# A third buffer for block outputs, and blocks of a routed feed-forward that two experts can share

### What does this kernel compute?

```python
x = x + linear_attention(layernorm_over_channels(x))     # 4 heads of 32, RMS norms
t = tokens(x)                                            # 16 * 1024 tokens of 128
xf = layernorm(t)
probs = softmax(xf @ gate_w + gate_b)                    # 8 experts
top2_vals, top2_idx = top_k(probs, 2)                    # their weights; all others are 0
for e in range(8):                                       # W1 128x256, W2 256x128
    y = gelu(xf @ W1[e] + b1[e]) @ W2[e] + b2[e]
    acc += cw[:, e] * y
x = from_tokens(t + acc)
```

### What does the change do?

There are three `rows_out` instead of two. A pair's rows are put into 20 blocks instead of 23. Nine of them are whole, with 256 rows of one expert as before; eleven are of two halves of 128 rows, and each half has an expert, a row position and a load of weights of its own. Rows beyond an expert's whole blocks lie in halves. A block of halves takes two row loads (64 KB each), two weight loads, four matmuls of 128 columns in the up product instead of two of 256, and four gelus of 128 columns instead of two of 256. The tail that is zeroed for each expert is 128 rows instead of 256. The plan is longer: 32 counted steps instead of 17, then the conversion of 64 x 128 row numbers with a comparison, and it is cut into six pieces that stand at separate places of VectorE's order. SyncE starts the zeroing once the first step of the plan is done, and waits for step 29 ahead of the pair's first load. Several slots and distances are moved by up to 3 units.

```diff
-BLOCKS = tuple(2 * TOK * size // ROWS + EXPERTS - 1 for size in GROUPS)
+WHOLE = tuple(-((EXPERTS * (ROWS - 1) - 2 * TOK * size) // ROWS) for size in GROUPS)
+SPLIT = tuple(-(-((2 * TOK * size - ROWS * whole + EXPERTS * (P - 1)) // P) // SUB)
+              for size, whole in zip(GROUPS, WHOLE))
+BLOCKS = tuple(whole + split for whole, split in zip(WHOLE, SPLIT))
...
-OUT_BUFS = 2
+IN_BUFS, OUT_BUFS = 2, 3
...
-UP, DOWN = 5.25, 10.5
-XT, GELU, TAKE_Y = 1, 1.5, 1.5
+UP, DOWN = 4.75, 10.25
+XT, GELU, TAKE_Y = 1, 1.5, 1.25
...
-SCALE, ADD, JOIN = 4, 6, 8.25
+SCALE, ADD, JOIN = 3.25, 6.75, 8
...
             def zero_tails(p):
-                sp.wait_ge(s_plan, PLAN * (p + 1))
+                sp.wait_ge(s_plan, PLAN * p + 1)
...
                 if j == 0:
                     for n in range(FIRST[p], FIRST[p] + GROUPS[p]):
                         sp.wait_ge(s_sent[n % 4], 256 * (n // 4 + 1))
                     sp.wait_ge(s_zeroed, 16 * EXPERTS * (p + 1))
+                    sp.wait_ge(s_plan, PLAN * p + 29)
...
+                else:
+                    parts = range(SUB * k, SUB * k + SUB)
+                    row = [rows_of(p, "part", PLAN_PART, i, SUB * SPLIT[p], REGION - P) for i in parts]
+                    expert = [rows_of(p, "part_e", PLAN_PART_E, i, SUB * SPLIT[p], (EXPERTS - 1) * P) for i in parts]
+                    wait(sp, s_bt, q - RING + 1)
+                    for i in range(SUB):
+                        sp.dma_start(xb[:, r, i, :], rows_in[p % IN_BUFS][bass.ds(row[i], P), :]).then_inc(s_xb[r], 16)
+                    wait(sp, s_yb, q - RING + 1)
+                    for i in range(SUB):
+                        sp.dma_start(wb[:, r, i, 0:B2_COL + CH],
+                                     experts[bass.ds(expert[i], P), 0:B2_COL + CH]).then_inc(s_wb[r], 16)
...
             def store_block(q):
                 p = group_of_block(q)
                 j, r = q - BLOCK0[p], q % RING
                 if j == 0 and p >= OUT_BUFS:
                     wait(sp, s_added, 2 * FIRST[p - OUT_BUFS + 1])
...
-                act.activation(hid[:, q % 2, k, :], h_ps[:, q % 2, k * ROWS:(k + 1) * ROWS], ACT.Gelu,
-                               bias=wb[:, q % RING, B1_COL + k:B1_COL + k + 1]).then_inc(s_gelu, 1)
+                parts, rows = PARTS[q], ROWS // PARTS[q]
+                for i in range(parts):
+                    last = act.activation(hid[:, q % 2, k, i * rows:(i + 1) * rows],
+                                          h_ps[:, q % 2, k * ROWS + i * rows:k * ROWS + (i + 1) * rows], ACT.Gelu,
+                                          bias=wb[:, q % RING, i, B1_COL + k:B1_COL + k + 1])
+                last.then_inc(s_gelu, 1)
...
                 for k in range(KT):
-                    last = pe.matmul(h_ps[:, q % 2, k * ROWS:(k + 1) * ROWS], wb[:, r, k * P:(k + 1) * P],
-                                     xt[:, q % 2, :], start=True, stop=True)
+                    for i in range(parts):
+                        last = pe.matmul(h_ps[:, q % 2, k * ROWS + i * rows:k * ROWS + (i + 1) * rows],
+                                         wb[:, r, i, k * P:(k + 1) * P], xt[:, q % 2, i * rows:(i + 1) * rows],
+                                         start=True, stop=True)
                 last.then_inc(s_up, 1)
```

More of the change, by code:

```diff
@@ L108, in fetch_slot, with kinds_of @@
     return turn if g == 0 else max(turn, fetch_slot(n - 1) + PERIOD)
+def kinds_of(g):
+    kinds, whole, split = [], 0, 0
+    for j in range(BLOCKS[g]):
+        if (j + 1) * WHOLE[g] >= (whole + 1) * BLOCKS[g]:
+            kinds.append((True, whole))
+            whole += 1
+        else:
+            kinds.append((False, split))
+            split += 1
+    return kinds
+KIND = [kind for g in range(len(GROUPS)) for kind in kinds_of(g)]
+PARTS = [1 if whole else SUB for whole, _ in KIND]
 BLOCK_SLOT = [block_slot(q) for q in range(ALL_BLOCKS)]
@@ L134, in uses_before, with parts_upto @@
     return (q - r + RING - 1) // RING
+def parts_upto(q):
+    return sum(PARTS[i] for i in range(q % RING, q + 1, RING))
 def build(nc, x, w_qkv, w_out, b_out, g_norm, g_out, gate_w, gate_b, w1, b1, w2, b2, out):
@@ L139, in build @@
     out_dram = out.rearrange("b c h w -> (b c) (h w)")
-    rows_in = [nc.dram_tensor(f"rows_in{i}", [REGION, CH], F32, kind="Internal").ap() for i in range(2)]
+    rows_in = [nc.dram_tensor(f"rows_in{i}", [REGION, CH], F32, kind="Internal").ap() for i in range(IN_BUFS)]
     rows_out = [nc.dram_tensor(f"rows_out{i}", [MAX_BLOCKS * ROWS, CH], F32, kind="Internal").ap() for i in range(OUT_BUFS)]
@@ L170, in build @@
         full = sb("full", [P, MOST])
+        part_i = sb("part_i", [P, MOST_P], I32)
+        part = sb("part", [P, MOST_P])
         upto_i = sb("upto_i", [P, EXPERTS, EXPERTS], I32)
         upto = sb("upto", [P, EXPERTS, EXPERTS])
-        block_i = sb("block_i", [P, MAX_BLOCKS], I32)
-        block_no = sb("block_no", [P, MAX_BLOCKS])
-        block_row = sb("block_row", [P, MAX_BLOCKS])
+        block_i = sb("block_i", [P, MAX_PARTS], I32)
+        block_no = sb("block_no", [P, MAX_PARTS])
+        whole_row = sb("whole_row", [P, MAX_WHOLE])
+        part_row = sb("part_row", [P, MAX_PARTS])
         g_norm_bc = sb("g_norm_bc", [P, P])
@@ L237, in build @@
         row_f = sb("row_f", [P, MAX_GROUP, 2, TILES])
-        tab = sb("tab", [P, 6, EXPERTS])
+        tab = sb("tab", [P, 12, EXPERTS])
+        bounds = sb("bounds", [P, EXPERTS + 1])
         tab_m = sb("tab_m", [P, EXPERTS, MOST])
[L240 to L245, removed]
+        tab_n = sb("tab_n", [P, EXPERTS, MOST_P])
+        tab_e = sb("tab_e", [P, 2, EXPERTS, EXPERTS])
+        tab_b = sb("tab_b", [P, 2, MAX_WHOLE, EXPERTS])
+        tab_c = sb("tab_c", [P, 2, MAX_PARTS, EXPERTS])
+        tab_s = sb("tab_s", [P, 4, MAX_PARTS])
+        moved = sb("moved", [P, 3, MAX_GROUP * 2 * TILES, EXPERTS])
+        moved_by = sb("moved_by", [P, 5, MAX_GROUP * 2 * TILES])
+        plan = sb("plan", [P, IN_BUFS, PLAN_LAST + EXPERTS], I32)
         xb = sb("xb", [P, RING, SUB, CH])
-        wb = sb("wb", [P, RING, WROW])
+        wb = sb("wb", [P, RING, SUB, WROW])
         xt = sb("xt", [P, 2, ROWS])
@@ L345, in zero_tails, with rows_of, load_block @@
             def zero_tails(p):
-                sp.wait_ge(s_plan, PLAN * (p + 1))
[L348 to L354, removed]
+                sp.wait_ge(s_plan, PLAN * p + 1)
+                wait(sp, s_bt, BLOCK0[p - IN_BUFS + 1] if p >= IN_BUFS else 0)
+                for row in values(plan[0:1, p % IN_BUFS, PLAN_LAST:PLAN_LAST + EXPERTS], EXPERTS, EXPERTS * CAP - P):
+                    sp.dma_start(rows_in[p % IN_BUFS][bass.ds(row, P), :], zeros[:, :]).then_inc(s_zeroed, 16)
+            def rows_of(p, name, first, i, count, top):
+                if i % VALUES == 0:
+                    some = min(VALUES, count - i)
+                    rows[name] = values(plan[0:1, p % IN_BUFS, first + i:first + i + some], some, top)
+                return rows[name][i % VALUES]
+            def load_block(q):
                 p = group_of_block(q)
                 j, r = q - BLOCK0[p], q % RING
+                whole, k = KIND[q]
                 if j == 0:
@@ L360, in load_block @@
                     sp.wait_ge(s_zeroed, 16 * EXPERTS * (p + 1))
+                    sp.wait_ge(s_plan, PLAN * p + 29)
                 if q == 0:
                     sp.wait_ge(s_experts, 16 * 5)
[L363 to L374, removed]
+                    sp.wait_ge(s_spare, 16 * IN_BUFS * SPARE)
@@ L401, in load_experts @@
                 sp.wait_ge(s_const, POOL_CONSTS)
[L402 to L405, removed]
+                for i in range(IN_BUFS):
+                    for j in range(SPARE):
+                        sp.dma_start(rows_in[i][EXPERTS * CAP + j * P:EXPERTS * CAP + (j + 1) * P, :],
+                                     zeros[:, :]).then_inc(s_spare, 16)
             wide = experts.rearrange("(e p) w -> e p w", p=P)
@@ L423, in _ @@
                     if g == BLOCK_SLOT[q] - 5:
-                        load_block(q, rows)
+                        load_block(q)
                     if g == BLOCK_SLOT[q] + DOWN + 4:
@@ L800, in attention @@
                     find_rows(n)
-                if g == at(n, DVE_SLOT["table"]) and n + 1 in FIRST + (BATCH,):
-                    make_plan(group_of(n))
+                if n + 1 in FIRST + (BATCH,):
+                    for i, step in enumerate((count_blocks, sum_blocks, share_blocks, place_blocks, write_plan, shift_rows)):
+                        if g == at(n, DVE_SLOT[f"table{i}"]):
+                            step(group_of(n))
             def stats1(base):
@@ L877, in find_rows @@
                 dve.tensor_copy(row_of[:, n % X1_RING, :, :], row_f[:, i, :, :]).then_inc(s_place, 1)
[L879 to L884, removed]
+            counts, full_of, part_of, full_upto, part_upto, taken, taken_before, from_row, part_gap, part_before, shift, \
```

(110 more changed lines are left out.)

111 lines of the change are left out of this document (61 added, 50 removed).

### What does the profiler show before the change?

How to read it: one execution, slowest core, us unless ns; L and a number is a source line. 1 busy time by engine, 2 the same in 40 slices (tenths; PEclk the granted TensorE clock), 3 DMA queues, 4 the chain that set the end, 5 groups by cost and what they waited for, 6 DMA issues and landing times. The chain is left out here.

```text
span 936.1 us, 15264 instructions
## 1 busy us (share of the span) xinstructions
PE 680.0 (73%) x3979; PEld 571.5 (61%) x3979; DVE 536.0 (57%) x1839; ACT 519.3 (55%) x1382; POOL 600.9 (64%) x602
## 2 busy tenths in 40 slices
PE   5564628788968797888888796979778877678700
PEld 3442427677757685767676685758576755667600
DVE  3586964757568565766666666757576555122211
ACT  1433326756656574747566575657484836356632
POOL 1107677161676777587876777677767777777274
PEclk9767769989979899888989797989998998999955
DMA  7300237566656768576767676756856687779522
GB/s 172 108 23 28 79 97 211 161 211 209 203 172 206 228 176 263 158 223 192 219 200 223 203 225 204 217 184 198 258 165 193 206 251 219 241 233 309 199 76 67
DMA packets 120862, 173.44 MB, mean 185 GB/s; under 512 B 20792, under 2 KB 82888, under 8 KB 120776
## 3 DMA queue, kind: packets, MB, share of 16 engines
q1 hardware_dynamic: 103352, 138.65, 48.1%
q0 software_dynamic: 16384, 33.59, 12.2%
q10 hardware_dynamic: 1040, 0.21, 0.1%
HBM read 112.86 MB, written 62.14 MB: 187 GB/s over the span
## 5 line engine op out<-in xcount | busy, mean ns | idle before, releaser
L484 POOL DMA_INDIRECT rows_in<-xf_tok,row_of x256 | 263.6, 1030 | 147.5 <-issue 75.6
L498 POOL DMA_INDIRECT y_rows<-rows_out,row_back x256 | 249.5, 975 | 94.8 <-issue 77.4
L1058 PE MATMUL y_ps<-wb,hid 128*128 128x128 f32 x1472 | 212.2, 290 | 79.3 <-DVE yb L932 61.5
L1058 PEld LDWEIGHTS y_ps<-wb,hid 128*128 128x128 f32 x1472 | 200.2, 204 | 106.4 <-issue 51.2
L1048 PE MATMUL h_ps<-xt,wb 128*128 128x256 f32 x736 | 211.9, 415 | 0.0
L594 ACT ACTIVATE hid<-h_ps,wb 128x256 f32<-128x256 f32 x368 | 158.8, 478 | 63.6 <-PE h_ps L1048 62.1
L932 DVE TENSOR_TENSOR yb<-y_ps,wb 128x256 f32<-128x256 f32 x184 | 77.0, 418 | 153.3 <-PE y_ps L1058 153.0
L1048 PEld LDWEIGHTS h_ps<-xt,wb 128*128 128x128 f32 x736 | 142.6, 212 | 21.4
L588 ACT ACTIVATE xt<-t_ps 128x256 f32<-128x256 f32 x184 | 71.4, 388 | 115.3 <-PE t_ps L1039 115.0
L581 ACT ACTIVATE y_rows<-y_rows,share 128x128 f32<-128x128 f32 x256 | 89.3, 407 | 69.6 <-DMA y_rows<-rows_out,row_back 69.3
L539 ACT ACTIVATE qkv<-ab,r 128x392 f32<-128x392 f32 x128 | 74.6, 588 | 82.8 <-PE ab L981 60.6
(11 more groups left out here) (165 smaller groups left out, 926.1 us busy)
## 6 DMA issues: line engine op xcount, KB each, us to landing
wb<-experts SPq DMA_DIRECT2D x184, 321.0 KB, 4.0
xb<-rows_in SPq DMA_DIRECT2D x184, 128.0 KB
rows_out<-yb SPq DMA_DIRECT2D x184, 128.0 KB, 3.4
rows_in<-zeros SPq DMA_DIRECT2D x78, 128.0 KB, 2.2
x_sb<-in_x_dram SPq DMA_DIRECT2D x16, 512.0 KB, 4.3
out_dram<-out_sb SPq DMA_DIRECT2D x32, 256.0 KB, 2.3
rows_in<-xf_tok,row_of POOLq DMA_INDIRECT x256
y_rows<-rows_out,row_back POOLq DMA_INDIRECT x256, 3.5
```

The source lines that it names most:

```text
L484: pool.indirect_dma_start(out=rows_in[group_of(n) % 2], out_offset=bass.IndirectOffsetOnAxis(ap=row_of[:, n % X1_RING, k, t:t + 1], axis=0 ...
L498: pool.indirect_dma_start(out=y_rows[:, r, k, :], out_offset=None, in_=rows_out[p % OUT_BUFS][0:BLOCKS[p] * ROWS, :], in_offset=bass.Indir ...
L1058: last = pe.matmul(y_ps[:, i * P:(i + 1) * P], hid[:, q % 2, k, i * P:(i + 1) * P], wb[:, r, HIDDEN + k * CH:HIDDEN + (k + 1) * CH], start ...
```

### How fast was the old version?

| what | before |
|---|---|
| median of three runs | 936.62 us (934.91 to 942.45) |
| the profiled execution | 937.83 us, its span 936.1 us |
| TensorE matmul (PE) | 680.0 us busy, 73% |
| TensorE weight load (PEld) | 571.5 us, 61% |
| GpSimd (POOL) | 600.9 us, 64% |
| VectorE (DVE) | 536.0 us, 57% |
| ScalarE (ACT) | 519.3 us, 55% |
| DMA | 173.44 MB in 120,862 packets |
| mean granted TensorE clock | 0.865 of full |

### What was predicted before the run?

The prediction took GpSimd, close to full in the middle, to bound the kernel; 8 us there, 4 us for the third place for outputs and 5 us at the end made 17 us less, about 919 us, range 902 to 940 us.

### Did it help?

The kernel now needs 2.2% less time.

The changed kernel takes 915.71 us (median of 10 runs, 913.72 to 919.04) where the kernel before, timed beside it, takes 935.22 us (10 runs, 929.12 to 942.45). The ratio is 0.9784, with a 95% interval of 0.9755 to 0.9812: 2.2% faster. The profiled execution took 915.28 us, its span 913.6 us. Of the four executions of one kernel further down, the one before with its plan moved, one took 3486.03 us: it counts in that kernel's median of 916.27 us and not in its ratio, which rests on the other three, 915.41 to 916.71 us.

The account below looks back on a forecast made before the run.

Parts of the forecast that it names:

- 8 us in the middle for 24 blocks less: Middle: fewer blocks cut part of GpSimd's small waits, 8 of the roughly 20 to 30 us it really waits.
- 4 us for the third place for outputs: SyncE's queue: no more wait for added rows, 26 us in six waits, so loads are not held; 4 us less.
- 5 us at the end: End: GpSimd's 17.1 us wait for last stores shortens with three blocks fewer and no held queue; 5 us less.
- The middle is GpSimd's: From 400 to 480 us: GpSimd has about 77 of 80 us taken, and no scatters or fetches are removed.
- off the path mostly: VectorE: the longer plan costs some 5 us a pair, an estimate, mostly not on the path that sets the time.
- 53 us of TensorE's work: TensorE: 24 blocks removed at some 2.2 us each at full clock, an estimate; not on GpSimd's path.
- the small waits that the forecast had in mind: Middle, in front of GpSimd: engines release each other in order, so removing blocks takes part of these waits away.
- 6 us here: End: a pair moves 15.1 MB instead of 13.3 MB with DMA 91% busy, costing 6 us.
- The way to the other side: Middle: 20.5 MB extra weights and 512-byte packets slow transfers, loads land late, 950 us; slower by over 1% had chance 0.16.

### Why was the prediction right in its time and wrong in its reason?

The forecast was 919 us, within 902 to 940, from 8 us in the middle for 24 blocks less, 4 us for the third place for outputs, and 5 us at the end. The kernel took 915.71 us. The sum came out near by luck: most of the gain came from a wait that no term of it names, and one of its three terms had the wrong sign.

**The main cause is the place of the plan in VectorE's order.** Before, VectorE computed a pair's plan, 4.4 us in one piece, between the two halves of the first-norm statistics of a sample two places on; GpSimd's power instruction waits for these statistics, and it stood idle for 4.3 to 4.4 us once a pair, behind a list that was otherwise full. The change cuts the plan into six pieces of which only the first, 1.2 us, stands in front. With the plan moved behind the statistics and nothing else changed, with 23 whole blocks and two places for outputs, the kernel took 916.27 us against 936.8 us: 0.9788 of before, where the full change has 0.9784. In the middle, the eight samples from the 8th to the 16th start of that power instruction, GpSimd's waiting for statistics fell from 22.1 to 4.6 us by that move, and to 2.3 us by the full change. Put back in one piece in front, the changed kernel's longer plan made GpSimd wait 7.6 us or more a pair and the kernel took 959.18 us, longer than before.

**The middle is GpSimd's, as forecast.** The prediction said that about 77 of 80 us of GpSimd are taken and that only its real waits can go. That held: the middle became 17.4 us shorter, with 19.8 us less of waiting for statistics, 4.5 us less of gaps ahead of scatters and 7.0 us more of busy time. After the change GpSimd's busy time, the gaps put down to issue and the wait for statistics make up 383 of 386 us. The step from there failed. It took the waits to be small ones that fewer blocks shorten, gave them 8 us, and said that the longer plan is "off the path mostly". The plan was what GpSimd waited for. In the waits of the kernel before this stood as one line, 22.1 us in eight waits of up to 4.4 us, released by `st`; the prediction never asked what VectorE did just ahead of it.

**Fewer blocks did not bring the time down by themselves.** The forecast took 53 us of TensorE's work away; its busy time fell from 680.0 to 637.5 us, but TensorE does not set the middle. The blocks of halves with the old slots, two places for outputs and the plan behind the statistics took 941.71 us against 935.48 us, 1.0061 of before, where the kernel with whole blocks and its plan moved had 0.9788. With the new slots, distances and three places for outputs the same step has the other sign: whole blocks took 924.01 us, 0.9859 of before, and blocks of halves 915.71 us. These are 8.3 us: the stretch ahead of the eighth sample gives 6.2 us and the middle 8.6, and the end takes 6.3 back. In the middle they show as the small waits that the forecast had in mind: the gaps ahead of GpSimd's scatters are 51.5 us with whole blocks and 36.0 us with halves, and the long ones end 0.8 us after VectorE has written the row numbers. But they only win back what the new slots cost whole blocks, 7.7 us against the plan moved alone. So what fewer blocks are worth depends on the slots around them, and the full change gains nothing that is clear of noise over moving the plan.

**The third place for outputs was sized right, as far as it was run alone.** It was given 4 us; alone it took the kernel from 936.8 to 933.32 us, 0.9964 (0.9941 to 0.9988). The 26 us of waiting in SyncE's queue went, and its wait for finished blocks grew by 24.7 us, so nearly all of that wait only moved. What the third place is worth inside the full change was not run.

**The end was wrong in its sign.** It was given 5 us less, as three blocks fewer and a queue that isn't held bring the last stores forward; from the start of the last scatter to the end it took 134.1 us after and 128.6 before, 5.5 more. GpSimd's wait for the last stores went from 17.1 to 18.3 us, and another 4.1 us of idle time came up ahead of the first fetch of the seventh pair. TensorE waited 22.6 us for rows of blocks in this stretch, 9.8 us before. It is the blocks of halves that lengthen it, and not the slots or the third place: whole blocks with all the rest of the change took 125.8 us here, 8.3 us less than with halves, and 10.4 us of waiting for rows. The extra weight bytes, which the prediction counted as 6 us here, are at most a part of that: with 29 MB of them left out this stretch took 131.7 us in one profile, and the kernel 912.55 us, 3.2 us less than the changed one. How the rest divides between smaller loads, SyncE's longer list and the order of its work stays open. The forecast's 1.8 MB more a pair would be some 14 MB in all; 9.8 MB were measured, because zeroing 128 rows instead of 256 takes 5 MB away (78 stores of 128 KB became 80 of 64 KB), which the forecast left out.

**The way to the other side** was that 20.5 MB more of weights and small packets slow every transfer, to 950 us. The DMA share rose from 0.71 to 0.75 between 400 and 480 us and GpSimd stayed full. That the blocks of halves can cost is true (941.71 us with the old slots and two places for outputs), though not shown to be by those bytes.

The 11.6 us won ahead of the eighth sample are explained in part only: moving the plan gave 2.6 us there, all of the change but the blocks 5.4 us, and the full change with its fewer blocks 11.6 us. A longer end and a middle 2.3 us longer than with the plan moved offset it, so that the full change and the move alone meet at 913.6 us of span each.

The Trainium skill's Perfetto Trace Analysis ("DMA Instruction — SWDGE (GPSIMD)") says that the profiler's end of such an instruction is when its descriptors are written, not when the data have moved. The trace agrees: in the changed kernel a fetch shows as 1018 ns on GpSimd and lands a median 4.0 us after it is issued. So the busy time of the 512 scatters and fetches is GpSimd's own work and not the transfers. The 66% that the page of the profile gives it is the mean over the whole span; in the middle GpSimd is 79% busy, and 19% are gaps, nearly all of 0.30 us, ahead of its indirect DMAs.

### What carries over to other kernels?

Where engines execute fixed lists, look at each wait of the fullest engine, however short, and read in the timeline what its releaser was doing in that time. A step that is needed much later and stands by chance in front of the awaited one costs nearly its whole length each time, and is cheap to move. A gap that the profile puts down to nothing is not always free of a cause either: the long ones here ended 0.8 us after VectorE wrote the numbers that GpSimd needed. When a change does several things, move the cheapest of them alone before crediting the largest: here a shift of one table entry gave all that a rewritten block scheme seemed to give.

### What did the runs show that was not expected?

- The fetches of GpSimd grew from a mean of 975 to 1018 ns with the change, the scatters fell from 1030 to 1015. Without the second weight loads the fetches were 1015 ns, with whole blocks and the plan moved 981, with whole blocks and the rest of the change 993, with the changed kernel's plan in one piece in front 1026. So it is not the weight bytes. The median fetch stayed at 0.94 to 0.95 us; a few got long. Of the 256 fetches 8 took more than 1.3 us before and 24 after, of the scatters 21 and 12. Every one of these long ones, 29 before and 36 after, begins while VectorE runs a `tensor_tensor` of 512 or 1024 columns whose two inputs both lie in SBUF, where this kernel keeps its working tiles, as here:

```profile
307.97 1.22 DVE L780 TENSOR_TENSOR qkv<-qkv,q_stat 128x1024 f32<-128x1024 f32 x1
308.08 1.95 POOL L558 DMA_INDIRECT y_rows<-rows_out,row_back  x1 [0.30 <-issue]
```

  All 65 end 0.80 to 0.91 us after that instruction of VectorE. None of the 11 that begin inside `qkv<-qkv,ab`, just as wide but with `ab` in PSUM, where TensorE puts its products, takes more than 0.97 us, neither before nor after. So the means differ with how many indirect DMAs fall on such a step of VectorE. No run changes this alone.
- A slot table is fitted to one scheme of blocks: whole blocks with the new slots and three places for outputs took 0.7% more than with the old slots and two (924.01 against 916.27 us, both with the plan behind the statistics), and blocks of halves with the old slots and two places 2.8% more than with the new ones and three (941.71 against 915.71 us). The slots and the third place were not taken apart in either.
